# Layer 0: where the first group's row maxima stand beside the second batch's V tiles

### What does this kernel compute?

```python
Q = proj(Wq, bq); K = proj(Wk, bk); V = proj(Wv, bv)      # 16 heads of 16
Q = Q * cos + _rotate_half(Q) * sin
K = K * cos + _rotate_half(K) * sin
scores = jnp.einsum('bhqd,bhkd->bhqk', Q, K) / scale
scores = jnp.where(causal, scores, jnp.float32(-jnp.inf))
attn = jax.nn.softmax(scores, axis=-1)
out = jnp.einsum('bhqk,bhkd->bhqd', attn, V)
```

### Which lines change?

The first group's 32 blocks leave the head of the attention's steps. Their chunks now alternate between banks 6 and 7, and four blocks (query tile t, the four heads) stand behind V tile t of the second batch, on TensorE as on VectorE, where they stand behind the last rotation. The forecast for the rest of the steps now begins with empty banks behind them.

```diff
@@ steps(L)
-            if L == 0:
-                seq = [("max", 0, i, j) for i, j in order] + seq
@@
+        FIRST_MAXES = [("max", 0, i, j) for i in range(TB) for j in range(4)]
+
+        def maxes_beside_v(t):
+            return FIRST_MAXES[4 * t:4 * t + 4]
@@ for L in range(2): the plan of waits and banks
             last_reader.clear()
+            rows_out = 0
+            for st in FIRST_MAXES if L == 0 else ():
+                for c in range(len(max_chunks(st[2]))):
+                    key = (L, b) + st + (c,)
+                    max_mm.plan(key)
+                    max_red.plan(key)
+                    take(key, ((6, 7)[rows_out % 2],), max_red, key)
+                    rows_out += 1
             plan = Forecast()
@@ VectorE, rotate_columns(b)
                 rotate(len(UNIT_PARTS) - 1)
+                for t in range(TB if b else 0):
+                    for st in maxes_beside_v(t):
+                        maxima(0, 0, st)
@@ VectorE, attend(L, b)
-                last_max = None
+                last_max = (L, b) + FIRST_MAXES[-1] + (1,)
@@ TensorE, rotate_columns(b)
                     v_rows(0, b, t)
+                    for st in maxes_beside_v(t) if b else ():
+                        max_products(0, 0, st)
```

### Where does the old version spend its time?

The page is one execution under the profiler, slowest core; times in us unless marked ns, Lnnn a source line. Parts: engine busy times, 40 slices in busy tenths (PEclk is TensorE's granted clock), DMA queues, the critical chain, the costliest instruction groups (busy, mean ns, idle before and its releaser), DMA issues.

```text
span 2042.1 us, 30347 instructions
## 1 busy us (share of the span) xinstructions
PE 1791.2 (88%) x9578; PEld 1320.9 (65%) x9578; DVE 1237.9 (61%) x2997; ACT 633.1 (31%) x1075; POOL 577.5 (28%) x897
## 2 busy tenths in 40 slices
PE   3789999973699999925899986999999999999998
PEld 2555555443598899913544444788788878877886
DVE  5477777647233333366455667766767676667667
ACT  7425565553222222244366553000100010011000
POOL 0623453236446452061056433101001001000010
PEclk7989999985799999967899997999999999999999
DMA  2582331222323321033842010100000000000001
GB/s 92 145 182 80 122 102 54 91 71 103 106 86 122 99 86 32 30 121 98 163 85 66 8 47 11 31 21 21 22 21 22 30 11 31 21 21 22 21 10 41
DMA packets 76070, 129.97 MB, mean 64 GB/s; under 512 B 10900, under 2 KB 45206, under 8 KB 75928
## 3 DMA queue, kind: packets, MB, share of 16 engines
q1 hardware_dynamic: 64840, 90.72, 15.7%
q0 software_dynamic: 11104, 37.63, 6.3%
HBM read 82.04 MB, written 46.27 MB: 63 GB/s over the span
## 4 chain that ended last, share of the span: by engine, by line
PE 74%; DVE 14%; ACT 4%; POOL 3%; issue 3%; DMA 1%; SPq 0%; POOLq 0%; DVEq 0%; ACTq 0%
PE PS L1886 51%; PE PS L2075 7%; PE PS L2087 6%; PE PS L1930 3%; DVE MP L1470 2%; POOL slot_mem L997 2%; PE PS L2183 1%; DVE AC L1819 1%; ACT PR L1181 1%; POOL STGR L923 1%; PE PS L2002 1%; PE PS L1934 1%; PE PS L2097 1%; DVE PR L1542 1%; PE PS L1912 1%
## 5 line engine op out<-in xcount | busy, mean ns | idle before, releaser
L1819 DVE SCALAR_TENSOR_TENSOR AC<-PS,WP,AC 128x256 f32<-128x256 f32 x896 | 392.9, 479 | 204.7 <-PE PS L1886 198.8
L1886 PE MATMUL PS<-EH,XH 128*128 128x512 f32 x1024 | 410.1, 401 | 0.3
L1886 PE MATMUL PS<-EH,XL 128*128 128x512 f32 x1024 | 404.7, 395 | 0.0
L1886 PE MATMUL PS<-EL,XH 128*128 128x512 f32 x1024 | 404.5, 395 | 0.0
L1181 ACT ACTIVATE PR<-PS 128x1024 f32<-128x1024 f32 (+4 forms) x448 | 274.3, 653 | 214.4 <-PE PS L2075 212.8
L1045 POOL TENSOR_TENSOR EL<-ER,EH 128x1024 fp32r<-128x1024 f32 x32 | 77.4, 2418 | 639.0 <-ACT EH L1278 639.0
L957 POOL TENSOR_SCALAR_AFFINE_SELECT PR<-PR 128x128 f32<-128x128 f32 x512 | 148.1, 293 | 366.6 <-ACT PR L1181 319.8
L1470 DVE TENSOR_REDUCE MP<-PS 128x1 f32<-128x512 f32 (+3 forms) x384 | 194.3, 552 | 71.1 <-PE PS L1930 41.8
L1886 PEld LDWEIGHTS PS<-EH,XH 128*128 128x128 f32 x1024 | 193.0, 189 | 45.5 <-DVE AC L1819 2.0
L1886 PEld LDWEIGHTS PS<-EH,XL 128*128 128x128 f32 x1024 | 193.0, 188 | 45.5
L1886 PEld LDWEIGHTS PS<-EL,XH 128*128 128x128 f32 x1024 | 193.2, 189 | 42.2
(11 more groups left out here) (311 smaller groups left out, 2671.5 us busy)
## 6 DMA issues: line engine op xcount, KB each, us to landing
slot_mem<-MR SPq DMA_DIRECT2D x68, 256.0 KB, 3.0
qk_mem<-STGR SPq DMA_DIRECT2D x32, 512.0 KB, 3.7
ER<-in_ew SPq DMA_DIRECT2D x64, 256.0 KB, 2.8
R<-in_w POOLq DMA_DIRECT2D x12, 896.0 KB, 5.1
Q<-qk_mem SPq DMA_DIRECT2D x48, 128.0 KB, 8.4
Q<-qk_mem POOLq DMA_DIRECT2D x48, 128.0 KB, 3.5
RW<-in_w POOLq DMA_DIRECT2D x6, 896.0 KB, 5.8
XT<-slot_mem SPq DMA_DIRECT2D x39, 128.0 KB, 2.0
```

Of the source, the lines that this page charges most:

```text
L1819: dve.scalar_tensor_tensor(out=acc, in0=PS[:, 2 + t % 4, e * D:(e + 1) * D], scalar=weights[:, t, e:e + 1], in1=acc, op0=ALU.mult, op1=ALU ...
L1886: ins = pe.matmul(out_, a, w, start=first and n == 0, stop=last and n == len(pairs) - 1, skip_group_check=True)
```

### What were the times without the change?

| what | value |
|---|---|
| time, median of 3 runs | 2048.16 us (2046.78 to 2053.84) |
| the profiled execution's own time | 2043.75 us |
| its span in the profile | 2042.1 us |
| TensorE matmuls (PE) busy | 1791.2 us, 88% |
| VectorE (DVE) busy | 1237.9 us, 61% |
| ScalarE (ACT) busy | 633.1 us, 31% |
| GpSimd (POOL) busy | 577.5 us, 28% |
| chain that ended last, by engine | PE 74%; DVE 14%; ACT 4%; POOL 3%; issue 3% |

### What happened to the run time?

About level: a run takes 0.27% more time than it did.

The change makes the kernel a little slower: median 2052.78 us (2048.75 to 2058.72, 12 runs) against 2046.60 us (2040.57 to 2053.84, 12 runs), ratio 1.0027 with a 95% interval of 1.0017 to 1.0037, or 6.2 us by the medians.

The account below looks back on a forecast made before the run. It took TensorE to be full from 150 us on, so an earlier delay reaches the end. V tiles 5.9 us, two banks 2 to 4 and clock 1 to 4 made about +10 us: 2058 us, range 2050 to 2068.

Parts of the forecast that it names:

- The step that failed: At the first score blocks: group 0's last KB loads land about 115.5 us or later, so the reductions start no sooner.
- explained that releaser away as a coincidence: At the old first block, put down to ACT: claimed this only says that both waits ended together.
- stand some 8 us for a landing: Behind V tile 0: in-order TensorE waits some 8 us for the KB rows, with tiles 1 to 7 after it.
- Seven V tiles at 0.84 us and two banks: During the reductions: V tiles 1 to 7 add 5.9 us; two banks break the unbroken run, 2 to 4 us more.
- A slower clock behind the stand: After TensorE's 8 us wait behind V tile 0: clock granted at 0.50 as after earlier idling, adding 1 to 4 us.
- the prediction's own terms: Over the reductions: 5.9 us for seven V tiles, 2 to 4 for two banks, 1 to 4 for the clock.
- return from quieter DMA later: Later in the kernel: something may come back from quieter DMA; no size given.
- The case named for the other side: If rows land by 110.7 us, reductions start 5.4 us sooner, lose about 4 us to interleaving; ends near 2046 us.
- the sum's first two terms: During the reductions: seven V tiles, 5.9 us, and the run broken by two banks, 2 to 4 us.

### Why the prediction missed

The prediction was 2058 us, some 10 us more than before; measured were 2052.78 us and 6.2 us more. It forecast the right direction and too large a size. That the measured time lies within its range of 2050 to 2068 us does not bear its account out: one step failed, and the range was wide enough to hold that.

The main cause of the outcome is the two banks. The move itself gains: the maxima begin 4.2 us after the first V tile and no longer 9.8 us after it, which is 5.6 us. But with two banks the 48 reductions take 33.6 us in place of 22.4, which is 11.2 us, and the difference, 5.6 us, is the loss. With the blocks left beside the V tiles and six banks, the reductions took 23.0 us and the kernel 2041.94 us, 4.8 us faster than before; with two banks and the blocks back behind the V tiles, they took 34.4 us and the kernel 2057.49 us; with six banks there, 22.4 us and 2047.43 us.

The step that failed: the prediction held that the reductions start no sooner, because the blocks need the rows of the first group of heads (group 0) and the last three loads of these, issued from 106.24 us, land only at about 115.5 us. In the kernel after, the first block ran at 111.36 us, right behind the first V tile, and waited for no load. The step was read from the wrong loads: the three loads of KB issued at 106.24 us belong to group 1. The queue issues group 0's loads first, then the stores of the second batch's first half, then group 1's; in the trace before, group 0's are the first three lines here (timeline of the sync engine's queue), and the median from issue to landing of its KB loads stands below:

```profile
75.88 3.27 SPq L757 DMA_DIRECT2D Q<-qk_mem  x6
79.25 1.30 SPq L757 DMA_DIRECT2D KA<-qk_mem  x3
80.65 1.74 SPq L757 DMA_DIRECT2D KB<-qk_mem  x3
94.34 7.04 SPq L797 DMA_DIRECT2D qk_mem<-STGR  x4
101.49 3.26 SPq L757 DMA_DIRECT2D Q<-qk_mem  x6
```

```profile
KB<-qk_mem SPq DMA_DIRECT2D x3, 128.0 KB, 8.7
```

So they were there at about 91 us, 15 us ahead of the first V tile. The old first block was released by ScalarE's last copy of V, as the trace said (the copy ended at 115.66 us, the block began at 115.71); the prediction explained that releaser away as a coincidence. TensorE did not stand some 8 us for a landing behind the first V tile, only 2.78 us for VectorE to free a bank, and 5.6 us that were really gained were missing from the sum.

Its other terms, one by one. Seven V tiles at 0.84 us and two banks were put at 5.9 us and 2 to 4 us, together 8 to 10; the reductions grew by 11.2, with whatever the clock cost in them. The trace gives the split: VectorE is idle 5.45 us ahead of the first reduction behind each of seven V tiles, 2.7 us ahead of others, and the remaining 3.1 us is overlap lost, since reductions that follow each other without a wait start closer together than one lasts (48 in 22.4 us, a mean of 0.47 us, at a mean length of 0.55 us). The mechanism was right, and the size near.

A slower clock behind the stand was put at 1 to 4 us. It came about in part: behind the 2.78 us the granted clock fell, as this window of the kernel after shows (bounds, length, busy time of TensorE's matmuls, its weight loads, VectorE, ScalarE and GpSimd, granted clock, DMA share, GB/s):

```profile
116.60:119.80 3.20, 3.14 (x17) 2.57 (x16) 1.70 (x4) 0.25 (x2) 0.00 (x0) 0.61 0.99 289
```

From the first matmul of V tiles 1, 2 and 5 to the next reduction it was 0.71, 0.72 and 0.55, and VectorE stood idle 1.14, 1.12 and 1.35 us; behind the other four, at 1.00, it stood idle 0.37 to 0.63 us. That makes an estimate of 1 to 2 us of the 11.2, which no run took apart; the chunks behind tiles 1 and 2 are also narrower. The mean over all reductions, 0.88 against 0.89 before, does not show this, because the clock fell before too (0.50 from 124 to 126 us), where the reductions ran on without a gap.

Less the 5.6 us gained at the start, the prediction's own terms, 8.9 to 13.9 us, give 3.3 to 8.3 us, around the measured loss. So the failed step accounts for the miss. No return from quieter DMA later was seen: from the exponential's first block on, both executions take 1897 us.

The case named for the other side, a start 5.4 us sooner, is what came true; it ended at 2046 us only because it priced the interleaving at about 4 us, where the sum beside it had 8 to 10. With its start and the price of the sum's first two terms it would have come out at 2.5 to 4.5 us slower, on the measured side.

The Trainium skill, "Perfetto Trace Analysis", section "Optimizing Tensor Performance", says that independent matmul groups should rotate through different banks, so that the evacuation of one overlaps the matmuls of the next. The runs here agree, and put a number on how many: beside the V tiles the reductions took 33.6 us with two banks, 25.8 with four and 23.0 with six.

### What carries over to other kernels?

When work is moved in between other work on an in-order engine, give the consumer a store, in banks, that lasts longer than the longest piece put in between: here a V tile of 0.84 us against reductions 0.47 us apart made two banks too few, while with four the move already paid. Two banks were too few even with nothing in between: behind the V tiles the reductions took 34.4 us with two and 22.4 with six. Before a wait is put on a load, find which load it is: follow the queue's own order from its first issue, and take the releaser that the trace names seriously. Price the favourable case with the same terms as the main sum; here that alone would have shown that even the early start ends slower.

### What did the runs show of the hardware?

With two banks the clock could be lower as well. With the blocks behind the V tiles and two banks, TensorE's granted clock was 0.93 at first and then 0.50, the lower of its two levels (1.2 of 2.4 GHz), from 125 us to the end of the reductions at 154.6 us, although the profile counts its matmuls busy in 28.84 of the 34.40 us; in that time its weight loads and matmuls kept waiting for VectorE to free a bank (12.2 and 5.1 us in all). With the same two banks and V tiles between the blocks, the granted clock was 0.88 over the reductions. So the kernel with less work between its blocks needed more time for the same reductions, 34.4 against 33.6 us.

The Trainium skill, "TensorE: Matmul & The Clock Gate", section "A second HAM failure mode: psum-queue depth-cycling", tells of a kernel in which TensorE's short idle times between groups of matmuls, as it cycles through banks, make its clock swing between the two levels. The run with two banks behind the V tiles fits this in that TensorE waited between its blocks and its clock was low, but here it stayed at 0.50 for some 30 us instead of swinging. That the waits, and not something else that comes with two banks, brought it down was not tried by itself; the same blocks in the same place with six banks had 0.89:

```profile
117.95:140.40 22.45, 19.06 (x82) 11.34 (x81) 22.42 (x49) 1.28 (x1) 0.00 (x0) 0.89 0.95 225
```
